# Block 0's first two v pieces moved between the turns of tiles 2 and 3, q1 and k1 computed whole behind them, the other v pieces spread anew

## The chip, the cores and the metric

The kernel runs on all 8 cores of one Trainium2 chip. Each core takes one sample of the batch (2048 tokens of 1024 numbers) and computes it alone; no core waits for another. The time is that of the slowest core in device microseconds (us), and a version is judged by the median of its runs. The engines are called as the profile calls them: PE (TensorE), DVE (VectorE), ACT (ScalarE), POOL (GpSimd) and SP (SyncE, which only issues transfers here).

## What is computed

A macaron layer: half a feed-forward, attention in chunks of 64 tokens, half a feed-forward.

```python
x = x + 0.5 * ffn(layernorm(x))            # "f1": complex product, W_real and W_imag 512x512
x = x + attn(layernorm(x))                 # q, k, v = h @ W_qkv; 16 heads of 64
x = x + 0.5 * ffn(layernorm(x))            # "f2": the same weights as f1

# attn, per chunk of 64 tokens and head
attn = softmax(where(mask, -65000, q @ k.T * SCALE))
out_local = attn @ v
cross = sigmoid(q . cum_k * SCALE)         # cum_k, cum_v: sums of chunk means before this chunk
out = out_local + 0.5 * cross * cum_v
return out @ W_out

# ffn, x split in halves real | imag
out_real = x_real @ W_real.T - x_imag @ W_imag.T + bias_real
out_imag = x_real @ W_imag.T + x_imag @ W_real.T + bias_imag
```

## The kernel before

The 2048 tokens of a core are 16 tiles of 128. Four tiles make a block, and attention runs block by block (`b` = 0 to 3). Every engine has a queue of its own, written out by hand, in which instructions run strictly in order; the engines meet only at semaphores. A wait at the head of an engine's queue therefore holds up all that stands behind it.

**Prologue.** PE builds the feed-forward weights, then computes f1 of tiles 0 to 3 in the order that the list `PRO` gives: "T" turns (transposes) a normalised tile for f1, "F" and "S" are f1's three matmul pieces, "L" turns the tile normalised for attention. PE's turns land in PSUM; ACT copies those of tiles 0 and 1 into `ln2t`, DVE those of tiles 2 and 3 (DVE also writes the normalised tile 3, line 903). While L2 and L3 are not there, `PRO` has half pieces: `qk_half(which, f, 0)` (line 522) computes q or k of a pair of heads for the first 256 tokens of the block, with 8 matmuls of 256 columns on line 530. So q0, k0 and q1 get first halves ahead of L2, and k1 behind L3; the second halves follow at the start of block 0.

**A block.** For `f` = 0 to 7, a pair of heads each, PE does `q_piece` (line 403), `scores(b, f - 1)` (line 443), `k_piece` (line 411), and from `f` = 2 on `v_piece(b, f - 2)` (line 422); a whole piece is 8 matmuls of 512 columns. v pieces 0 to 3 hold the first 512 columns of v for the tiles 0 to 3 of the block, 4 to 7 the second 512. So a v piece needs only one tile of `ln2t`. Behind `f` = 7 come `scores(b, 7)`, v6 and v7, the first piece of the f1 tile 4 (line 370), the gates (line 455), `chunk_sums` (line 465, it needs all v pieces in SBUF) and the two other pieces of that tile; then another f1 tile, the products with v (line 502), two more f1 tiles and the output product (line 392).

**The queues beside PE.** ACT copies each piece out of PSUM (lines 736, 743, 730), in the order in which PE makes them, and takes the exponentials (line 716). DVE sums k (line 939), takes the maximum and subtracts it (`soft_sub`, lines 930 and 932), sums and inverts (`soft_end`, lines 917 and 921). Behind the last k piece it first computes the running sums for the gates and then does `soft_sub(7)`; ACT copies v7 only after the exponential of unit 7. POOL scales the probabilities (`scale_p`, line 1042) once DVE has inverted the sums; `soft_end(0)` stands behind `soft_sub(1)` in DVE's queue. SP then transposes them (`turn_p`, line 1139), and the normalised f1 tiles (line 1132), by DMA.

**Weights.** POOL issues the loads, which convert from f32 to bf16, in this order: `load_qk(0)`, `load_v(0)`, `load_qk(1)` at the start, then, between its tile work of the prologue, `load_qk(2)`, `load_qk(3)`, `load_v(1)`, and four parts of the output weights from `f` = 1 on. Each is 1 MB in bf16 (the output parts half of that). Pieces q and k of `f` need `load_qk(f // 2)`; v0 to v3 need `load_v(0)`, v4 to v7 `load_v(1)`. Only block 0 waits for them:

```python
if b == 0 and f % 4 == 0:
    te.wait_ge(s_wl[4 + f // 4], 16)
```

**Banks.** `PIECES` lists all pieces in the order in which they complete; the four PSUM banks of `D` go round in that order, and `EMPTIED` says which semaphore count means that a bank is free again.

Of the kernel before, what the change touches and what calls it, by code (L numbers as in the profile page):

```python
# [17 lines left out]
NB = 4  # L18
# [27 lines left out]
PIECES = []  # L46
for _t in range(NS):
    PIECES += [("f1", _t, w) for w in ("r", "i", "s")]
for _b in range(NB):
    for _f in range(8):  # L50
        PIECES += [("q", _b, _f), ("k", _b, _f)]
        if _f >= 2:
            PIECES += [("v", _b, _f - 2)]
    PIECES += [("v", _b, 6), ("v", _b, 7)]
    for _k, _t in [FFN_A[_b], FFN_B[_b]] + FFN_C[_b]:
        PIECES += [(_k, _t, w) for w in ("r", "i", "s")]
    for _t in range(4 * _b, 4 * _b + 4):
        PIECES += [("w", _t, 0), ("w", _t, 1)]
    for _k, _t in FFN_D[_b]:
        PIECES += [(_k, _t, w) for w in ("r", "i", "s")]  # L60
# [51 lines left out]
for _b in range(NB):  # L112
    for _f in sorted(SIDE[_b]):
# [11 lines left out]


PRO = [("T", 0), ("T", 1), ("F", 0), ("S", 0), ("T", 2), ("F", 1), ("S", 1), ("T", 3), ("F", 2),
       ("S", 2), ("L", 0), ("F", 3), ("L", 1), ("S", 3), ("q", 0), ("k", 0), ("q", 1), ("L", 2),
       ("L", 3), ("k", 1)]
TURNS = [d for d in PRO if d[0] in "TL"]  # L130
TURN_AT = {d: k for k, d in enumerate(TURNS)}

# [41 lines left out]
def build_program():  # L174
# [11 lines left out]
    with ExitStack() as st:  # L186
# [167 lines left out]
        def _(te):  # L354
# [52 lines left out]
            def k_piece(b, f):  # L407
                d = ("k", b, f)
                empty_bank(d)
                for i in range(8):  # L410
                    mm = te.matmul(bank(d), wqk[:, 1, i, f * 128:f * 128 + 128], ln2t[:, i, :],  # L411
                                   start=i == 0, stop=i == 7)
                mm.then_inc(s_piece, 1)
# [121 lines left out]
            for what, t in PRO:  # L535
                if what in "qk":
                    te.wait_ge(s_la, 2)
                    qk_half(what, t, 0)
                    continue
                if what == "F":  # L540
                    te.wait_ge(s_te, t + 1)
                    if t == 0:

                        te.wait_ge(s_wd, 4)
                        te.wait_ge(s_wr, 4)
                    ffn_piece("f1", t, "r")
                    ffn_piece("f1", t, "i")
                    continue
                if what == "S":
                    te.wait_ge(s_ts, t + 1)  # L550
                    ffn_piece("f1", t, "s")
                    continue
                wait_norm(te, "n1" if what == "T" else "n2", t)
                if what == "T" and t < 2:

                    te.wait_ge(s_wr, t + 1)
                    te.wait_ge(s_set, 2)
                elif what == "T":
                    te.wait_ge(s_ts, t - 1)
                else:  # L560

                    te.wait_ge(s_ts, 3 + t % 2)
                src = stage[:, STAGED["n1" if what == "T" else "n2", t] % 3, :]
                for i in range(8):
                    mm = te.transpose(turn_ps(what, t)[:, i, :], src[:, i * 128:i * 128 + 128], idn[:])
                mm.then_inc(s_tp, 1)
                if what == "T":
                    for i in range(4):
                        for h in range(2):
                            o = h * 512 + i * 128  # L570
                            mm = te.matmul(sums_ps(t)[:, i, :], src[:, o:o + 128], idn[:],
                                           start=h == 0, stop=h == 1, skip_group_check=True)
                    mm.then_inc(s_tm, 1)

            for b in range(NB):
                if b == 0:
                    te.wait_ge(s_le, 2)
                    te.wait_ge(s_cst, 16)
                else:
                    for t in range(4 * b, 4 * b + 4):  # L580
                        te.wait_ge(s_tr[t], tr_count("n2", t))
                if b == 0:
                    qk_half("q", 0, 1)
                    qk_half("k", 0, 1)
                    qk_half("q", 1, 1)
                    scores(0, 0)
                    qk_half("k", 1, 1)
                else:
                    q_piece(b, 0)
                    k_piece(b, 0)  # L590
                for f in range(1, 8):
                    if b > 0 or f > 1:
                        q_piece(b, f)
                        scores(b, f - 1)
                        k_piece(b, f)
                    if f >= 2:
                        v_piece(b, f - 2)
                scores(b, 7)
                v_piece(b, 6)
                v_piece(b, 7)  # L600
                kind, t = FFN_A[b]
                wait_turned(kind, t)
                ffn_piece(kind, t, "r")
                gates(b)
                chunk_sums(b)
                ffn_piece(kind, t, "i")
                te.wait_ge(s_xp, XP_AT[kind, t])
                ffn_piece(kind, t, "s")
                prefix_sums(b)
                ffn_tile(*FFN_B[b])  # L610
                pv(b, 0)
                for kind, t in FFN_C[b]:
                    ffn_tile(kind, t)
                pv(b, 2)
                te.wait_ge(s_aev, 4 * b + 2)
                if b == 0:
                    te.wait_ge(s_wo, 64)
                for t in range(4 * b, 4 * b + 4):
                    out_tile(t)
                for kind, t in FFN_D[b]:  # L620
                    ffn_tile(kind, t)

        @block.scalar
        def _(sc):
# [84 lines left out]
            for b in range(NB):  # L709
# [14 lines left out]
                def evict_v(f):  # L724
# [4 lines left out]
                    half, i4 = f // 4, f % 4  # L729
                    sc.copy(v_sb[:, i4, half * 512:half * 512 + 512], bank(d)).then_inc(s_ev, 1)  # L730

                for f in range(8):
                    u = 8 * b + f
                    d = ("q", b, f)
                    sc.wait_ge(s_piece, PIECE_AT[d] + 1)
                    sc.copy(qT[:, f, :], bank(d)).then_inc(s_ev, 1)  # L736

                    d = ("k", b, f)
                    sc.wait_ge(s_piece, PIECE_AT[d] + 1)
                    if u >= 2:  # L740
                        sc.wait_ge(s_smm, u - 1)
                        sc.wait_ge(s_kred, u - 1)
                    sc.copy(kT[:, f % 2, :], bank(d)).then_inc(s_ev, 1)  # L743
                    if f >= 1:
                        exp_unit(f - 1)
                    if f >= 2:
                        evict_v(f - 2)
                    if 1 <= f < 7:
                        sc.wait_ge(s_exp, u)
                        seed(f - 1)  # L750
                    for which, t in SIDE[b].get(f, []):
                        normalise(which, t)
# [498 lines left out]
```

## Time and profile before

| | us |
|---|---|
| median of 3 runs | 367.46 |
| lowest, highest | 365.17, 368.06 |
| the profiled execution | 365.52 |
| its span (core 4, the slowest) | 364.0 |
| spans of the 8 cores | 362.3 to 364.0 |

The span runs from the first to the last instruction of a core; the profiled execution has 1.5 us around it. All times in the trace are counted from the start of the span of core 4, if no other core is named. A row of the timeline gives the start, the time until the last of its merged instructions ends, engine, line, operation, tile written <- tiles read, shapes and count; in brackets stands the idle time ahead of it and what ended it. Matmuls overlap: a piece of 8 matmuls of 512 columns shows 1.89 us but the next may start 1.73 us after it.

### The profile page before, as it was taken

The numbers are of one execution on the slowest core, as the hardware profiler recorded it, in microseconds if no ns is written. First come the engines' busy times: TensorE is split into PE (matmuls) and PEld (weight loads), VectorE is DVE, ScalarE is ACT, GpSimd is POOL, SyncE is SP. The second block draws the span as 40 slices with busy tenths as digits, with TensorE's granted clock in tenths as the row PEclk, the third lists the DMA queues.
The fourth block names the chain that finished last, engine by engine and source line by source line (L and its number), as shares of the span: only waits on it lengthen the run. The fifth ranks groups of instructions, "written<-read, shape, count | busy, mean of one in ns | idle before, by whom it ended". The sixth has DMA issues, their size and how long they took to land.

```text
span 364.0 us, 8505 instructions; the slowest of 8 cores (362.3 to 364.0 us)
## 1 busy us (share of the span) xinstructions
PE 341.4 (94%) x2748; PEld 164.8 (45%) x2792; DVE 245.8 (68%) x436; ACT 192.3 (53%) x373; POOL 199.1 (55%) x150
## 2 busy tenths in 40 slices
PE   4598899998999999999999999999999999999995
PEld 3455644444444444444444444444444444445442
DVE  3977587487544876684496867685396564685886
ACT  1885355545743664489233655479332658444450
POOL 6596169935211786669600786759700565930392
PEclk9999999999999999999999999999999999999999
DMA  7999999999646322316616292313607221324147
GB/s 172 281 219 161 136 150 168 129 179 139 160 67 224 71 55 52 59 32 74 100 20 241 45 181 53 73 32 59 115 2 259 39 51 32 74 43 176 31 90 287
DMA packets 79371, 41.23 MB, mean 113 GB/s; under 512 B 60384, under 2 KB 74976, under 8 KB 79328
## 3 DMA queue, kind: packets, MB, share of 16 engines
q1 hardware_dynamic: 64688, 32.03, 40.8%
q0 software_dynamic: 14496, 8.39, 18.8%
q8 instruction: 23, 0.38, 0.4%
q10 hardware_dynamic: 144, 0.26, 0.2%
q14 instruction: 20, 0.16, 0.2%
HBM read 25.99 MB, written 8.39 MB: 94 GB/s over the span
## 4 chain that ended last, share of the span: by engine, by line
PE 87%; DVE 4%; issue 3%; DMA 2%; ACT 1%; POOL 1%; DVEq 0%; SPq 0%; ACTq 0%; POOLq 0%
PE D L370 21%; PE D L422 15%; PE D L392 15%; PE D L411 15%; PE D L403 14%; DMA x_sb<-x_in 2%; PE D L530 1%; PE PVt L443 1%; PE SS L443 1%; DVE x_sb L832 1%; PE PVt L489 1%; POOL stage L1022 1%; PE PVt L455 1%; DVE bn L797 1%; PE PVt L502 1%
## 5 line engine op out<-in xcount | busy, mean ns | idle before, releaser
L1022 POOL TENSOR_SCALAR stage<-x_sb,negm,rstd 128x1024 bf16<-128x1024 f32 x39 | 46.7, 1197 | 76.5 <-ACT rstd L651 75.1
L1027 POOL TENSOR_TENSOR x_sb<-x_sb,bias_sb 128x1024 f32<-128x1024 f32 x32 | 75.3, 2353 | 21.4 <-ACT stage L672 17.3
L1042 POOL TENSOR_TENSOR P<-P,smr 128x512 bf16<-128x512 bf16 x32 | 33.4, 1043 | 50.8 <-DVE smr L921 50.8
L422 PE MATMUL D<-wv,ln2t 128*128 128x512 bf16 x249 | 59.0, 379 | 0.7 <-issue 0.5
L403 PE MATMUL D<-ln2t,wqk 128*128 128x512 bf16 x232 | 56.1, 379 | 0.6 <-issue 0.2
L411 PE MATMUL D<-ln2t,wqk 128*128 128x512 bf16 x232 | 55.2, 380 | 1.3 <-issue 1.3
L392 PE MATMUL D<-wo,qT 128*128 128x512 bf16 x248 | 54.8, 379 | 1.3 <-issue 0.8
L636 ACT ACTIVATE junk<-x_sb,negm 128x1024 bf16<-128x1024 f32 x28 | 32.2, 1149 | 20.4 <-DVE negm L813 20.4
L743 ACT CAST kT<-D 128x512 bf16<-128x512 f32 x32 | 18.8, 586 | 40.9 <-PE D L411 39.7
L392 PEld LDWEIGHTS D<-wo,qT 128*128 128x128 bf16 x256 | 24.8, 98 | 29.9 <-issue 0.2
L422 PEld LDWEIGHTS D<-wv,ln2t 128*128 128x128 bf16 x256 | 24.8, 98 | 29.4
L403 PEld LDWEIGHTS D<-ln2t,wqk 128*128 128x128 bf16 x240 | 23.4, 98 | 28.4 <-issue 0.2
L1035 POOL TENSOR_TENSOR lnf<-lnf 128x512 bf16<-128x512 bf16 x28 | 32.3, 1153 | 5.3 <-DMA lnf<-stage 5.3
L736 ACT CAST qT<-D 128x512 bf16<-128x512 f32 x32 | 18.6, 581 | 30.3 <-PE D L403 25.2
L864 DVE SCALAR_TENSOR_TENSOR x_sb<-D,x_sb 128x1024 f32<-128x1024 f32 x13 | 15.9, 1224 | 27.5 <-PE D L392 27.5
L832 DVE TENSOR_TENSOR x_sb<-D,x_sb 128x1024 f32<-128x1024 f32 x24 | 29.4, 1224 | 6.5 <-PE D L370 6.1
L370 PE MATMUL D<-wd,lnf 128*128 128x512 bf16 x128 | 33.8, 387 | 0.0
L370 PE MATMUL D<-wr,lnf 128*128 128x512 bf16 x125 | 32.9, 380 | 0.4 <-DVE x_sb L864 0.2
L370 PE MATMUL D<-ws,lnf 128*128 128x512 bf16 x118 | 31.5, 385 | 1.6 <-ACT lnf L679 0.7
L411 PEld LDWEIGHTS D<-ln2t,wqk 128*128 128x128 bf16 x240 | 21.3, 98 | 23.1
L939 DVE TENSOR_REDUCE ksum<-kT 128x8 f32<-128x512 bf16 x32 | 21.9, 685 | 12.9 <-ACT kT L743 11.9
L730 ACT CAST v_sb<-D 128x512 bf16<-128x512 f32 x32 | 18.7, 585 | 19.7 <-PE D L422 19.7
(119 smaller groups left out, 464.7 us busy)
## 6 DMA issues: line engine op xcount, KB each, us to landing
x_sb<-x_in SPq DMA_DIRECT2D x16, 512.0 KB, 7.9
y_out<-x_sb SPq DMA_DIRECT2D x15, 512.0 KB, 3.2
wqk<-w_qk POOLq DMA_DIRECT2D x4, 1024.0 KB, 25.1
wv<-w_v POOLq DMA_DIRECT2D x2, 1024.0 KB, 30.9
wo<-w_out POOLq DMA_DIRECT2D x4, 512.0 KB, 22.1
bias_sb<-bias_in SPq DMA_DIRECT2D x1, 512.0 KB, 11.5
PT<-P SPq DMA_TRANSPOSE x32, 2.5
lnf<-stage SPq DMA_TRANSPOSE x28, 3.1
```

Source lines behind the costliest of these rows:

```text
L370: mm = te.matmul(bank(d), lhs[:, at + i, :], w[:, i, :], start=i == 0, stop=i == 3)
L392: mm = te.matmul(bank(("w", t, h)), attT[:, i, t % 4 * 128:t % 4 * 128 + 128], wo[:, i, h * 512:h * 512 + 512], start=i == 0, stop=i == 7)
L403: mm = te.matmul(bank(d), wqk[:, 0, i, f * 128:f * 128 + 128], ln2t[:, i, :], start=i == 0, stop=i == 7)
L411: mm = te.matmul(bank(d), wqk[:, 1, i, f * 128:f * 128 + 128], ln2t[:, i, :], start=i == 0, stop=i == 7)
L422: mm = te.matmul(bank(d), ln2t[:, i, i4 * 128:i4 * 128 + 128], wv[:, i, half * 512:half * 512 + 512], start=i == 0, stop=i == 7)
L636: a_step.up(sc.activation(junk[:], xs(t), AF.Square, bias=negm[:, m], accum_out=ssq[:, m]))
L832: v.tensor_tensor(xs(t), ps, xs(t), ADD).then_inc(s_add, 1)
L939: v.tensor_reduce(ksum[:, f, 1:9].unsqueeze(2), kT[:, f % 2, :].rearrange("p (c k) -> p c k", k=64), axis=AX.X, op=ADD).then_inc(s_kred, 1)
L1022: g.tensor_scalar(stage[:, k % 3, :], xs(t), negm[:, m:m + 1], rstd[:, m:m + 1], ADD, MULT).then_inc(s_n[which], 1)
L1027: g.tensor_tensor(xs(t), xs(t), bias_sb[:], ADD).then_inc(s_b1 if which == "n1" else s_b3, 1)
L1035: g.tensor_tensor(lhs[:, 8:12], lhs[:, 0:4], lhs[:, 4:8], ADD).then_inc(s_xp, 1)
L1042: g.tensor_tensor(p3, p3, smr[:, u % 2].unsqueeze(2).broadcast_to((128, 8, 64)), MULT).then_inc(s_pn, 1)
```

## The change

The first two v pieces of block 0 go into the prologue, whole: v0 where q1's first half stood (behind k0's first half, ahead of L2), v1 where k1's first half stood (behind L3). q1 and k1 are then computed as whole pieces in the loop of block 0, as in the other blocks. The six other v pieces of block 0 go by the table `V_AT`: v2 behind k2, v3 behind k3, none behind k4, v4 behind k5, v5 behind k6, none behind k7, and v6 and v7 behind scores 7 as before. (Before: v0 to v5 behind k2 to k7.) `PIECES` has the same order, so the banks follow, and ACT copies v0 and v1 ahead of q0. The order of the other blocks, and all transfers and their order in the queues, stay.

```diff
+V_AT = [{2: 2, 3: 3, 5: 4, 6: 5}] + [{f: f - 2 for f in range(2, 8)} for _b in range(1, NB)]
+
 for _b in range(NB):
+    if _b == 0:
+        PIECES += [("v", 0, 0), ("v", 0, 1)]
     for _f in range(8):
         PIECES += [("q", _b, _f), ("k", _b, _f)]
-        if _f >= 2:
-            PIECES += [("v", _b, _f - 2)]
+        if _f in V_AT[_b]:
+            PIECES += [("v", _b, V_AT[_b][_f])]
     PIECES += [("v", _b, 6), ("v", _b, 7)]
...
-       ("S", 2), ("L", 0), ("F", 3), ("L", 1), ("S", 3), ("q", 0), ("k", 0), ("q", 1), ("L", 2),
-       ("L", 3), ("k", 1)]
+       ("S", 2), ("L", 0), ("F", 3), ("L", 1), ("S", 3), ("q", 0), ("k", 0), ("v", 0), ("L", 2),
+       ("L", 3), ("v", 1)]
...
+                if what == "v":
+                    v_piece(0, t)
+                    continue
...
                 if b == 0:
                     qk_half("q", 0, 1)
                     qk_half("k", 0, 1)
-                    qk_half("q", 1, 1)
-                    scores(0, 0)
-                    qk_half("k", 1, 1)
                 else:
                     q_piece(b, 0)
                     k_piece(b, 0)
                 for f in range(1, 8):
-                    if b > 0 or f > 1:
-                        q_piece(b, f)
-                        scores(b, f - 1)
-                        k_piece(b, f)
-                    if f >= 2:
-                        v_piece(b, f - 2)
+                    q_piece(b, f)
+                    scores(b, f - 1)
+                    k_piece(b, f)
+                    if f in V_AT[b]:
+                        v_piece(b, V_AT[b][f])
...
+                if b == 0:
+                    evict_v(0)
+                    evict_v(1)
...
-                    if f >= 2:
-                        evict_v(f - 2)
+                    if f in V_AT[b]:
+                        evict_v(V_AT[b][f])
```

## Rows read from the trace of the kernel before

**Rows 1.** The page: busy time of PE; shares of the chain that ended last.

```profile
PE 341.4 (94%) x2748; PEld 164.8 (45%) x2792; DVE 245.8 (68%) x436; ACT 192.3 (53%) x373; POOL 199.1 (55%) x150
PE 87%; DVE 4%; issue 3%; DMA 2%; ACT 1%; POOL 1%; DVEq 0%; SPq 0%; ACTq 0%; POOLq 0%
```

**Rows 2.** The timeline of PE around L2 and L3, from q0's first half on.

```profile
32.44 2.78 PE L530 MATMUL D<-ln2t,wqk 128*128 128x256 bf16 x24 [0.60 <-ACT ln2t L683]
35.59 0.61 PE L565 MATMUL SS<-idn,stage 128*128 128x128 bf16 x8 [0.37 <-POOL stage L1022]
37.20 0.61 PE L565 MATMUL PVt<-idn,stage 128*128 128x128 bf16 x8 [1.01 <-DVE stage L903]
...
38.86 2.78 PE L530 MATMUL D<-ln2t,wqk 128*128 128x256 bf16 x24 [0.18 <-issue]
...
43.40 1.67 PE L403 MATMUL D<-ln2t,wqk 128*128 128x512 bf16 x7 [0.21 <-issue]
```

**Rows 3.** The timeline of POOL: issue of the two halves of wv; first scaling.

```profile
6.35 0.89 POOL L1007 DMA_DIRECT2D wv<-w_v  x1
...
36.46 0.97 POOL L1007 DMA_DIRECT2D wv<-w_v  x1
48.67 1.04 POOL L1042 TENSOR_TENSOR P<-P,smr 128x512 bf16<-128x512 bf16 x1 [11.25 <-DVE smr L921]
```

**Rows 4.** DMA issues of 6 to 7 us: size, us from issue to landing.

```profile
wv<-w_v POOLq DMA_DIRECT2D x1, 1024.0 KB, 29.7
```

**Rows 5.** DMA issues of 36 to 38 us, the same columns.

```profile
wv<-w_v POOLq DMA_DIRECT2D x1, 1024.0 KB, 32.1
```

**Rows 6.** The timeline of PE in block 0 (v4, k7's end, v5) and early in block 1.

```profile
69.35 1.89 PE L422 MATMUL D<-wv,ln2t 128*128 128x512 bf16 x8
...
73.80 1.24 PE L411 MATMUL D<-ln2t,wqk 128*128 128x512 bf16 x5
74.88 1.89 PE L422 MATMUL D<-wv,ln2t 128*128 128x512 bf16 x8
...
113.81 1.89 PE L403 MATMUL D<-ln2t,wqk 128*128 128x512 bf16 x8
...
117.62 1.89 PE L403 MATMUL D<-ln2t,wqk 128*128 128x512 bf16 x8
```

**Rows 7.** The timeline of PE behind k7: v6 and v7, tile 4, chunk sums, products with v.

```profile
76.95 3.63 PE L422 MATMUL D<-wv,ln2t 128*128 128x512 bf16 x16
80.42 1.03 PE L370 MATMUL D<-ws,lnf 128*128 128x512 bf16 x3
...
81.82 0.61 PE L465 MATMUL PVt<-v_sb,cst 128*32 128x256 bf16 x16
82.36 1.04 PE L370 MATMUL D<-wd,lnf 128*128 128x512 bf16 x4
...
89.55 0.29 PE L502 MATMUL SS<-PT,v_sb 64*64 64x64 bf16 x12 [1.44 <-issue]
90.04 0.81 PE L370 MATMUL D<-ws,lnf 128*128 128x512 bf16 x3 [0.21 <-issue]
```

**Rows 8.** The timeline of ACT behind k7: copy of k7, copy of v7.

```profile
75.25 0.59 ACT L743 CAST kT<-D 128x512 bf16<-128x512 f32 x1 [1.61 <-PE D L411]
...
80.82 0.58 ACT L730 CAST v_sb<-D 128x512 bf16<-128x512 f32 x1
```

**Rows 9.** The timeline of DVE behind k7: `soft_sub(7)`.

```profile
79.48 0.70 DVE L932 TENSOR_TENSOR SS<-SS,smx 128x512 f32<-128x512 f32 x1
```

**Rows 10.** DMA queues of 52 to 56 us: packets, MB, share of 16 engines.

```profile
q0 software_dynamic: 983, 0.53, 115.3%
```

**Rows 11.** DMA queues of 64 to 68 us, the same columns.

```profile
q0 software_dynamic: 559, 0.32, 86.2%
q1 hardware_dynamic: 559, 0.14, 55.7%
```

**Rows 12.** The timeline of PE on core 6: first f1 piece behind the products with v.

```profile
87.93 1.02 PE L370 MATMUL D<-ws,lnf 128*128 128x512 bf16 x4
```

**Rows 13.** The timeline of PE early in the prologue: first turn, f1 of tiles 0 and 1.

```profile
11.91 1.01 PE L565 MATMUL SS<-idn,stage 128*128 128x128 bf16 x8 [3.84 <-POOL stage L1022]
...
18.02 1.91 PE L370 MATMUL D<-wd,lnf 128*128 128x512 bf16 x4
...
22.52 1.03 PE L370 MATMUL D<-wd,lnf 128*128 128x512 bf16 x4
```

## The prediction

> **What bounds the kernel now.** I read the page first. PE is busy for 94% of the span, and 87% of the chain that ended last is PE [rows 1]. So time can only come from two places: PE's few waits, or matmul time that goes away. The change removes no arithmetic; what it can win is the waits where it acts. The timeline of PE around the turns [rows 2] shows them: 0.37 us ahead of L2 (POOL's normalised tile 2), 1.01 us ahead of L3 (tile 3, written late by DVE), 0.18 us behind it. The half pieces also cost something: 24 matmuls of 256 columns take 2.78 us, so a half piece is 0.93 us and two are 1.86 us, against 1.73 us for a whole piece (v6 and v7 together take 3.46 us, from 76.95 to 80.42 us [rows 7]). If all else held, the change would win about 1.5 us: one half piece of work (0.87 us) goes ahead of L3, the 0.35 us of gaps behind L3 are covered, and q1 is 0.13 us and k1 0.13 us cheaper.
>
> But both moved v pieces need weights earlier, and so does v4. Therefore I next read when wv lands. Issue and landing of its first half: 6.35 + 29.7 = 36.05 us; of the second: 36.46 + 32.1 = 68.56 us [rows 3 to 5]. Before, v0 starts far behind the first, and v4 at 69.35 us [rows 6], only 0.8 us behind the second. The rest of the argument is what PE, in order, does about these two times.
>
> **Part 1, the prologue.** PE would reach v0 at 32.44 + 2 x 0.93 = 34.30 us [rows 2]. Its weights land at 36.05 us. A consumer starts about 0.2 us behind its release: k7's matmuls end at 75.04 us and ACT's copy starts at 75.25 us [rows 6, 8]. So v0 starts at 36.25 us, and PE has waited 1.95 us, with L2 and L3 behind v0 in its queue. Neither turn then waits: the tile for L3 was ready by 37.20 us [rows 2], and PE comes to L3 at 38.43 us. From v0's start on it is a sum: v0 1.73, L2 and L3 0.45 each, v1 1.73, two second halves 1.86, q1 1.73, scores 0 with their mask 0.56, k1 1.73; together 10.24 us, so q2 starts at 46.5 us. Before, q2 started at 43.40 us [rows 2] without v0 and v1, which with 2 x 1.73 makes 46.86 us. The prologue therefore gives back 0.36 us of the 1.5 us. ACT's two copies of v0 and v1 lie in its idle time there. PE's wait is hidden by nothing; if the weights were there, it would be the full 1.5 us.
>
> **Part 2, v4 and its weights.** The step with a v piece takes 5.53 us (v4 to v5, 69.35 to 74.88 us) and without one 3.81 us (113.81 to 117.62 us) [rows 6]. Behind q2 come two steps with v (v2, v3), one without (q4, k4) and q5, scores 4, k5: 46.5 + 11.06 + 3.81 + 3.81 = 65.2 us is when PE reaches v4. Before, 18 pieces lay ahead of v4 (q and k of 0 to 6, v0 to v3), now 16 do (q and k of 0 to 5, v0 to v3), so v4 asks for its weights 4.15 us earlier than at 69.35 us. They land at 68.56 us if nothing in the DMA queues changes. Does it? The weight loads (queue q0) share the engines with SP's transposes (q1). Before the transposes crowd in, q0 moves 0.53 MB in 4 us; among them 0.32 MB in 4 us, with as many packets of q1 as of q0 [rows 10, 11]. The first transposes follow POOL's scaling at 48.67 us [rows 3], which waits for DVE behind scores 1, which stands directly behind q2; so they come later by 46.5 - 43.4 = 3.1 us. In these 3.1 us q0 moves up to 3.1 x (0.133 - 0.080) = 0.16 MB more, worth 1.2 us at the free rate and 2.1 us at the crowded one. The bounds are 0 and 2.1 us; I take 1.2 us, because before the crowd the rate is the free one. So the weights land at 67.4 us, v4 starts at 67.6 us, and PE has waited 2.4 us (3.5 us with nothing gained). Behind v4 in PE's queue stand q6, scores 5 and all else. ACT, DVE and POOL only catch up in that time.
>
> The Trainium skill (DMA: Bandwidth & Descriptors, Queues, rings and completion order) says that each DMA engine goes round its queues by packets. The equal counts of 559 and 559 agree [rows 11].
>
> **Part 3, the end of the block.** From v4's start to k7's end it is v4 1.73, a step with v 5.53 and one without 3.81, 11.07 us: k7 ends at 78.65 us, where it ended at 74.88 us (v5's start) before [rows 6]. That is +3.8 us. Had v4 not waited, it would still be +1.4 us, for one v piece more now lies ahead of k7 (+1.73) with 0.36 us won. Whether that piece is got back behind k7 decides this part. There, scores 7 now come directly behind k7 and must wait for ACT's copy: it ended at 75.84 us, 0.96 us behind k7 [rows 8]. PE idles 1.0 us where v5 stood. Then scores 0.25, v6 and v7 3.46, tile 4's first piece 0.95 and the gates 0.45 us: PE reaches the chunk sums 6.1 us behind k7. They need the copy of v7, which ACT makes behind the exponential of unit 7, which waits for DVE's `soft_sub(7)`; that ended at 80.18 us, 5.3 us behind k7, and the copy at 81.40 us, 6.5 us behind it [rows 8, 9]. This chain hangs on k7's copy, not on scores 7, so it does not get shorter. The chunk sums start at 6.6 us behind k7, where it was 81.82 - 74.88 = 6.94 us [rows 6, 7]. Only 0.34 us of the 1.73 us come back. Sum so far: +3.76 - 0.34 = +3.4 us. All later blocks take the same time.
>
> **Part 4, a stall that may go.** Ahead of the last 12 products with v, PE stood 1.44 us with nothing that the profile names, and 0.21 us more ahead of the next piece [rows 7]; core 6 has no such stall and starts this piece at 87.93 us instead of 90.04 us [rows 7, 12]. It fell into the time of most crowded DMA queues, and I read it as instructions that come late. Now the place is passed over 3 us later, when the output weights are in and SP has caught up. It can stay (0) or go (-1.65 us); I take half, -0.8 us.
>
> **Sum.** -0.36 + 1.73 + 2.4 - 0.34 - 0.8 = +2.6 us. Against the profiled execution's own 365.52 us this is 368.1 us; the median of the runs lies 1.94 us above that execution, so I forecast 367.46 + 2.6 = 370.1 us, 0.7% slower. With its own bounds (landing 68.56 us and the stall kept: +4.6; landing 66.5 us and the stall gone: +0.9) this case runs from 368.4 to 372.1 us.
>
> **Rivals.**
>
> *The weights for v4 come in time* (the waits at v4 and v0 are small). Then the sum is -0.36 + 1.73 - 0.34 - 0.8 = +0.2 us, 367.7 us; with v0's wait gone too, 366.5 us. This ends as not slower. It takes wv's second half to land by 65.0 us instead of 68.56 us. Against it: even the upper bound of what the queues free is 2.1 us. For it: landing times differ by core and run. Chance 0.15.
>
> *The queues free nothing and the stall stays.* +3.4 + 1.2 = +4.6 us, 372.1 us: the wait of 3.5 us at v4, from rows 5 in full. It decides over 1% as soon as the landing is above 67.6 us with the stall kept. Chance 0.25.
>
> *PE slows behind its wait.* Four matmuls of 512 columns took 1.70 us to the next start early in the prologue (from 18.02 us) and 0.87 us later (from 22.52 us) [rows 13]: 0.425 and 0.217 us for 512 columns, the two levels 1.2 and 2.4 GHz. Slow matmuls were seen behind 3.84 us of idleness, though PE had not yet run fast before that. If the 2.4 us at v4 bring the lower level back, a piece costs 1.73 us more; one to two pieces at that level give +1.7 to +3.5 us on top of the forecast, 371.8 to 373.6 us. Against it: the stalls of 1.4 us here bring no slow matmuls. Chance 0.08.
>
> The Trainium skill (TensorE: Matmul & The Clock Gate, Why this matters for your kernels) warns that idle gaps between bursts of matmuls put the array back to the lower clock. That is this rival; no row here shows such a fall in mid-kernel.
>
> *All of the 1.5 us is kept* and the stall of part 4 goes: at most 3.1 us faster, 364.3 us. It needs both weight halves early and a shorter chain behind k7. Chance 0.02.
>
> The forecast itself has 0.50.
>
> **How the numbers follow.** The range that leaves out 2 in 10 runs from 367.4 us (the first rival) to 372.9 us (the second, and half of the third). Two measurements of this kernel tell 1% apart, 3.7 us: slower means above 371.1 us. That is the second and third rival nearly in full and a sixth of the forecast, 0.37. Faster by over 1% is 0.03, the rest, 0.60, lies within.
>
> **What would show it.** In the timeline of PE: v0 waits for the DMA of wv for about 2 us and L2 and L3 for nothing; q2 starts near 46.5 us; v4 waits 2 to 3.5 us for the DMA of wv; scores 7 wait 1 us for ACT's kT; the chunk sums wait half a microsecond for ACT's v_sb. The prediction is wrong if v4 does not wait, if wv lands in the trace at another time than 66.5 to 68.6 us, or if another engine's wait grows between tile 4 and block 1.

## The result, and the profile after

The changed kernel takes 368.4 us (median of 20 runs) against 366.98 us for the kernel before (median of 20 runs beside it). The ratio is 1.0046, with a 95% interval from 1.0025 to 1.0067: slower by 1.7 us (0.9 to 2.5 us). Runs in which one die ran at a lower clock and over 1% longer are left out of all ratios and means over runs here, but not of the two medians. The profiled execution took 368.31 us; its slowest core is core 1 with a span of 366.8 us.

The page of the changed kernel, busy time and chain (they answer to [rows 1]); line numbers have moved by up to 6 (lines 403, 411, 422, 443 of before are 407, 415, 426, 447):

```profile
PE 348.0 (95%) x2776; PEld 163.4 (45%) x2776; DVE 245.8 (67%) x436; ACT 192.1 (52%) x373; POOL 198.9 (54%) x150
...
PE 80%; DMA 10%; DVE 3%; issue 2%; POOL 2%; ACT 2%; DVEq 0%; SPq 0%; ACTq 0%; POOLq 0%
PE D L374 20%; PE D L396 15%; PE D L426 13%; PE D L407 13%; PE D L415 12%; DMA wv<-w_v 8%; DMA x_sb<-x_in 2%; POOL stage L1028 1%; PE PVt L493 1%; PE PVt L447 1%; PE SS L447 1%; PE PVt L506 1%; PE SS L506 1%; ACT junk L639 1%; PE PVt L469 1%
```

The chain that ended last now runs through the load of wv, where it was PE before. PE's busy time is 6.6 us longer than on the page before, with no arithmetic added and 16 matmuls fewer. Most of that is no real work: on core 4 of the kernel before, 44 matmul records are missing (2748 matmuls beside 2792 weight loads), and their time with them. Over the eight cores the mean busy time goes only from 344.5 to 345.1 us. What is real on core 1 are slow matmuls, as its timeline of PE shows (it answers to [rows 2, 6, 7]):

```profile
32.37 2.09 PE L534 MATMUL D<-ln2t,wqk 128*128 128x256 bf16 x16 [0.60 <-ACT ln2t L686]
35.30 1.89 PE L426 MATMUL D<-wv,ln2t 128*128 128x512 bf16 x8 [0.85 <-DMA wv<-w_v]
37.03 0.61 PE L572 MATMUL SS<-idn,stage 128*128 128x128 bf16 x8
37.47 0.61 PE L572 MATMUL PVt<-idn,stage 128*128 128x128 bf16 x8
...
45.42 1.89 PE L407 MATMUL D<-ln2t,wqk 128*128 128x512 bf16 x8
...
62.59 1.90 PE L415 MATMUL D<-ln2t,wqk 128*128 128x512 bf16 x8
66.75 2.57 PE L426 MATMUL D<-wv,ln2t 128*128 128x512 bf16 x8 [2.26 <-DMA wv<-w_v]
69.11 2.94 PE L407 MATMUL D<-ln2t,wqk 128*128 128x512 bf16 x8
...
72.23 1.90 PE L415 MATMUL D<-ln2t,wqk 128*128 128x512 bf16 x8
...
77.76 1.90 PE L415 MATMUL D<-ln2t,wqk 128*128 128x512 bf16 x8
80.70 0.32 PE L447 MATMUL SS<-kT,qT 64*64 64x64 bf16 x16 [1.04 <-ACT kT L749]
...
86.16 0.62 PE L469 MATMUL PVt<-v_sb,cst 128*32 128x256 bf16 x16 [0.17 <-ACT v_sb L733]
...
92.10 0.45 PE L506 MATMUL SS<-PT,v_sb 64*64 64x64 bf16 x32
92.48 1.04 PE L374 MATMUL D<-ws,lnf 128*128 128x512 bf16 x4
```

Read from the top: v0 waits for the DMA of wv, both turns wait for nothing, q2 starts at 45.42 us, v4 waits 2.26 us for wv, scores 7 idle 1.04 us for ACT's copy of k7, the chunk sums 0.17 us for the copy of v7. At the products with v all 32 matmuls go through without the stall of [rows 7]. What stands out is between 66.75 and 72.23 us: v4 takes 2.36 us to the next piece instead of 1.73 us, and q6 with its scores 3.12 us instead of 2.07 us (from 56.71 to 58.78 us two steps earlier). The stretches of 2 us on core 1 (columns: stretch, length and busy time of PE, PEld, DVE, ACT, POOL, granted clock, DMA share, GB/s) say why:

```profile
66.00:68.00 2.00, 1.25 (x6) 0.66 (x7) 0.79 (x2) 0.00 (x0) 2.00 (x2) 0.95 1.37 179
68.00:70.00 2.00, 2.00 (x7) 0.62 (x5) 0.00 (x0) 0.59 (x2) 1.68 (x3) 0.50 1.37 183
70.00:72.00 2.00, 2.00 (x11) 0.63 (x9) 0.00 (x0) 0.49 (x1) 1.85 (x2) 0.70 1.38 188
```

The granted clock is 0.50 behind the wait, 1.2 instead of 2.4 GHz. It costs 0.63 + 1.05 = 1.7 us. The Trainium skill (TensorE: Matmul & The Clock Gate, Why this matters for your kernels) has that an idle gap between bursts sends the array to the lower clock; core 1 agrees, with the 0.50 behind 2.26 us of idleness; that not every wait of this length does it is shown in the last section.

Issue (timeline of POOL, core 1) and landing (DMA issues of 5.9 to 7 us and of 32 to 39 us, core 1) answer to [rows 3 to 5]: wv lands at 6.78 + 28.4 = 35.2 us and at 36.39 + 30.2 = 66.6 us.

```profile
6.78 0.88 POOL L1013 DMA_DIRECT2D wv<-w_v  x1
...
36.39 0.97 POOL L1013 DMA_DIRECT2D wv<-w_v  x1
50.51 1.04 POOL L1048 TENSOR_TENSOR P<-P,smr 128x512 bf16<-128x512 bf16 x1 [13.15 <-DVE smr L927]
```
```profile
wv<-w_v POOLq DMA_DIRECT2D x1, 1024.0 KB, 28.4
```
```profile
wv<-w_v POOLq DMA_DIRECT2D x1, 1024.0 KB, 30.2
```

Behind k7 ACT waits for DVE's subtraction as before and copies v7 last; the timeline of ACT on core 1 (it answers to [rows 8]):

```profile
84.94 0.60 ACT L719 ACTIVATE P<-SS 128x512 bf16<-128x512 f32 x1 [1.41 <-DVE SS L938]
85.43 0.58 ACT L733 CAST v_sb<-D 128x512 bf16<-128x512 f32 x1
```

Core 1 is not like all the others. Core 3 did not wait at v4, but 3.08 us at v0, and its clock fell there; timeline and stretch of core 3:

```profile
36.58 2.45 PE L426 MATMUL D<-wv,ln2t 128*128 128x512 bf16 x8 [3.08 <-DMA wv<-w_v]
38.82 1.06 PE L572 MATMUL SS<-idn,stage 128*128 128x128 bf16 x8
```
```profile
38.00:40.00 2.00, 2.00 (x15) 1.45 (x14) 0.01 (x1) 0.59 (x1) 0.00 (x0) 0.50 1.30 152
```

The eight cores of one profile say more than the slowest one. For each core I took from PE's timeline the time from q0's first half to the chunk sums, the waits for wv, and the unnamed stall around the products with v (waits put down to "issue" of over 0.3 us); the table has means over the eight cores, in us, and counts cores with a granted clock of under 0.95 from 33 to 45 or 64 to 80 us.

```
kernel                     q0 to        wait   wait   unnamed  clock     q0 of block 0  span
                           chunk sums   at v0  at v4  stall    fell on   to q0 of 1
before                     49.73        -      0      0.75     0 cores   77.45          363.14
changed                    52.19        1.84   0.65   0.09     4         79.06          364.64
e1 other weights v4        51.36        1.98   0      0.16     3         78.32          364.45
e2 other weights v0, v1    56.03        0.51*  4.67   0.09     7         82.90          369.20
e3 other weights both      49.36        0.48*  0      0.49     0         76.81          363.68
e4 v late                  50.01        2.02   0.02   0.18     2         77.16          363.15
e5 changed again           52.93        2.15   0.83   0.09     5         79.86          365.94
e6 v late, filled          49.71        0.56   0.04   0.53     0         77.54          363.44
e7 v5 behind k7            52.30        2.08   1.61   0.09     5         79.17          365.30
e8 half q1 and v           49.90        0.64   0.16   1.20     1         78.46          364.18
e9 load order              52.05        2.06   0      0.17     2         79.05          364.76
e10 loop part only         55.38        -      2.84   0.09     7         82.32          367.54
e11 one part of wo         50.25        -      0      0.00     0         77.18          362.85
e12 v late again           49.69        1.93   0      0.09     2         76.56          362.36
* L3's wait for its tile; there is none for wv
```

Two waits have no column of their own. In the kernel before, q2 waited for its weights (wqk) on cores 0, 1 and 6, 0.28 us in the mean of eight; in the changed kernel PE comes to q2 later, and no core waits there. Timeline of PE, kernel before, core 1:

```profile
42.87 1.89 PE L403 MATMUL D<-ln2t,wqk 128*128 128x512 bf16 x8 [1.21 <-DMA wqk<-w_qk]
```

And in e9, q6 waits for wqk on six cores, 0.75 us in the mean. In e1, the profile puts 2.64 us of idle time ahead of v0 on core 2 down to L3's tile; it is counted as v0's wait.

Between q0 of block 1 and the end all kernels take the same (means of 253.6 to 254.1 us). So all that the change does is in block 0. It adds 2.46 us up to the chunk sums, the smaller stall takes 0.66 us off, some 0.2 us come off elsewhere, and 1.6 us are left at block 1; the ratio says 1.7 us.

The row "before" can be set only with care beside rows from other chips. The mean of the eight spans over the runs of the kernel before is 365.3 us on the chip of group 1, 365.2 us in group 2 and 363.5 us in group 3, against 363.14 us in its one profile. On the first two chips the kernel before was thus 2 us longer than this row; no profile of it was taken there, so where these 2 us lie stays open. The rows of a group can be compared with each other; against the kernel before, the ratios count.

### The profile page after: what moved, and what is told of

It reads as the page before. It is cut to its first block, busy times and chain, and to the rows that moved or that the text cites. A ratio compares the mean times of both kernels' runs of the same rounds, so it can differ in the third digit from the quotient of the medians.

```text
span 366.8 us, 8513 instructions; the slowest of 8 cores (362.2 to 366.8 us)
## 1 busy us (share of the span) xinstructions
PE 348.0 (95%) x2776; PEld 163.4 (45%) x2776; DVE 245.8 (67%) x436; ACT 192.1 (52%) x373; POOL 198.9 (54%) x150
## 4 chain that ended last, share of the span: by engine, by line
PE 80%; DMA 10%; DVE 3%; issue 2%; POOL 2%; ACT 2%; DVEq 0%; SPq 0%; ACTq 0%; POOLq 0%
PE D L374 20%; PE D L396 15%; PE D L426 13%; PE D L407 13%; PE D L415 12%; DMA wv<-w_v 8%; DMA x_sb<-x_in 2%; POOL stage L1028 1%; PE PVt L493 1%; PE PVt L447 1%; PE SS L447 1%; PE PVt L506 1%; PE SS L506 1%; ACT junk L639 1%; PE PVt L469 1%
## 5 line engine op out<-in xcount | busy, mean ns | idle before, releaser
L426 PE MATMUL D<-wv,ln2t 128*128 128x512 bf16 x256 | 60.5, 382 | 3.1 <-DMA wv<-w_v 3.1
L407 PE MATMUL D<-ln2t,wqk 128*128 128x512 bf16 x248 | 59.6, 384 | 0.0
L415 PE MATMUL D<-ln2t,wqk 128*128 128x512 bf16 x248 | 58.9, 380 | 0.0
L396 PE MATMUL D<-wo,qT 128*128 128x512 bf16 x256 | 55.9, 379 | 0.2
L407 PEld LDWEIGHTS D<-ln2t,wqk 128*128 128x128 bf16 x248 | 24.5, 99 | 30.4 <-issue 2.4
L1041 POOL TENSOR_TENSOR lnf<-lnf 128x512 bf16<-128x512 bf16 x28 | 32.3, 1153 | 3.8 <-DMA lnf<-stage 3.8
L374 PE MATMUL D<-ws,lnf 128*128 128x512 bf16 x128 | 33.7, 387 | 0.3 <-issue 0.3
L838 DVE TENSOR_TENSOR x_sb<-D,x_sb 128x1024 f32<-128x1024 f32 x24 | 29.4, 1224 | 4.8 <-PE D L374 4.4
L415 PEld LDWEIGHTS D<-ln2t,wqk 128*128 128x128 bf16 x248 | 22.0, 98 | 23.8
```

The source lines that it names most:

```text
L374: mm = te.matmul(bank(d), lhs[:, at + i, :], w[:, i, :], start=i == 0, stop=i == 3)
L396: mm = te.matmul(bank(("w", t, h)), attT[:, i, t % 4 * 128:t % 4 * 128 + 128], wo[:, i, h * 512:h * 512 + 512], start=i == 0, stop=i == 7)
L407: mm = te.matmul(bank(d), wqk[:, 0, i, f * 128:f * 128 + 128], ln2t[:, i, :], start=i == 0, stop=i == 7)
L426: mm = te.matmul(bank(d), ln2t[:, i, i4 * 128:i4 * 128 + 128], wv[:, i, half * 512:half * 512 + 512], start=i == 0, stop=i == 7)
L838: v.tensor_tensor(xs(t), ps, xs(t), ADD).then_inc(s_add, 1)
L1041: g.tensor_tensor(lhs[:, 8:12], lhs[:, 0:4], lhs[:, 4:8], ADD).then_inc(s_xp, 1)
```

## The experiments

Three groups of four, each on one chip beside runs of the kernel before; the three groups ran on different chips.

**Group 1: which wait, and where do the v pieces belong.** Theory W: the two waits for wv, and the clock behind them, are the loss. Rivals: the loss is made behind k7; or only the prologue's wait matters.

e1, no wait at v4:

```diff
-                half, i4 = f // 4, f % 4
+                half, i4 = (0 if b == 0 else f // 4), f % 4      # v_piece; s_wl[5] is awaited in block 1
```

> The changed kernel, but v4 to v7 of block 0 multiply by the first half of wv instead of the second, so v4 has no wait for the second half (block 1 waits for it instead; the v of the second 512 columns in block 0 is therefore another one). Theory W (PE's two waits for wv, and the lower clock behind them, carry the loss): the wait at v4 is gone, that at v0 stays (1 to 3 us by core), k7 ends about 2 us earlier on the cores that waited at v4; the kernel is within 1 us of the kernel before. Rival E (the loss is made behind k7: scores 7 idle for 1 us and the chunk sums wait for ACT, and the waits for wv only take the place of other waits): no gain over the changed kernel, 1.5 to 2 us above the kernel before.

Measured: ratio to the kernel before 0.9952 (0.9935 to 0.9969). The wait at v4 is gone on all cores. On core 3 of this run v0 waits 1.23 us, and the next wait of PE is that of scores 7:

```profile
36.01 1.89 PE L428 MATMUL D<-wv,ln2t 128*128 128x512 bf16 x8 [1.23 <-DMA wv<-w_v]
77.31 0.32 PE L449 MATMUL SS<-kT,qT 64*64 64x64 bf16 x16 [1.04 <-ACT kT L751]
```

That is 1.8 us faster than before, more than the 1 us that W allowed; rival E is out. Not all of this is due to the edit: by the traces e1 takes 0.83 us less than the changed kernel up to the chunk sums (51.36 us, 52.19 us), and the rest comes with the chip, as said under the table.

e2, no wait at v0:

```diff
-                                   wv[:, i, half * 512:half * 512 + 512], start=i == 0, stop=i == 7)
+                                   (wqk[:, 0:2, i, 0:256] if b == 0 and f < 2
+                                    else wv[:, i, half * 512:half * 512 + 512]),
+                                   start=i == 0, stop=i == 7)
```

> The changed kernel, but v0 and v1 of block 0 multiply by the first columns of q's and k's weights, which are there, so v0 does not wait for wv (v2 does; v0 and v1 are therefore other numbers). Theory W: L2 and L3 come 1 to 2 us earlier, but wv's second half does not, so v4 waits longer by as much (2 to 3.5 us on every core) and more cores get the lower clock behind it (0.50 granted, +1.5 us): 0 to 1.5 us slower than the changed kernel, 2 to 4 us above the kernel before. Rival P (the wait in the prologue is the loss): 1 to 2 us faster than the changed kernel, equal to the kernel before.

Measured: 1.0096 (1.0066 to 1.0126), 3.5 us slower than before. PE gets to v4 earlier and waits there, 6.13 us on core 1, and 7 of 8 cores fall to the lower clock. Timeline of core 1 and its stretch from 69 to 73 us:

```profile
69.24 3.57 PE L426 MATMUL D<-wv,ln2t 128*128 128x512 bf16 x8 [6.13 <-DMA wv<-w_v]
```
```profile
69.00:73.00 4.00, 3.76 (x9) 1.31 (x10) 0.00 (x0) 0.10 (x1) 3.29 (x2) 0.50 1.36 183
```

Rival P is out: taking the prologue's wait away makes the kernel slower as long as v4 stands where it does. The fall is longer here than in the changed kernel: on core 1, v4 and q6 with its scores take 6.5 us, 2.7 us more than at full clock.

e3, both edits together:

> Both of the edits above together: no wait for wv in block 0 at all. Theory W: the prologue's gain of 1.5 us is there, one v piece more ahead of k7 costs 1.73 us, 0.34 us come back behind k7, and the unnamed stall of PE at the products with v stays away: 0.1 to 1.0 us faster than the kernel before, 2 to 3 us faster than the changed kernel, and the granted clock is 1.00 in every window of block 0. Rival E: 1.5 us above the kernel before.

Measured: 0.9922 (0.9892 to 0.9951), 2.9 us faster than before; W's sign, and more than its 1.0 us. Every core takes 49.3 to 49.5 us to the chunk sums. The clock is 1.00 everywhere. The 1.04 us ahead of scores 7 are still there: they do not come from the waits for wv. The traces say less than the ratio: up to the chunk sums it is 0.37 us less than in the profile before. On one chip, e3 takes 2.0 us less than e1 up to there (49.36 us, 51.36 us).

e4, the loop's v pieces late:

```diff
-V_AT = [{2: 2, 3: 3, 5: 4, 6: 5}] + ...
+V_AT = [{4: 2, 5: 3, 6: 4, 7: 5}] + ...
```

> The changed prologue (v0, v1 between the turns), but the loop's v pieces late: v2 behind k4, v3 behind k5, v4 behind k6, v5 behind k7. PE reaches v4 at about 69.0 us, behind the landing of wv's second half at 66 to 68 us, and scores 7 stand behind v5 again. Theory W: no wait at v4, no idle time ahead of scores 7; k7 ends at 74.5 us instead of 74.9 us: 0.3 to 1 us faster than the kernel before, on cores where the wait at v0 brings the lower clock up to 1.7 us more than that. Rival (where the v pieces of the loop stand does not matter, PE is full anyway): as the changed kernel, 1.5 to 2 us above the kernel before.

Measured: 0.9935 (0.9909 to 0.9961), 2.4 us faster than before, again more than the traces show against the profile of another chip. No core waits over 0.2 us at v4. Two cores still lose their clock at v0; timeline and stretch of core 3:

```profile
36.68 2.36 PE L426 MATMUL D<-wv,ln2t 128*128 128x512 bf16 x8 [2.88 <-DMA wv<-w_v]
38.83 1.06 PE L572 MATMUL SS<-idn,stage 128*128 128x128 bf16 x8
```
```profile
38.00:42.00 4.00, 4.00 (x24) 2.59 (x23) 1.39 (x2) 0.59 (x1) 0.00 (x0) 0.58 1.27 144
```

**Group 2: the clock, the end of the block, a better prologue.**

e5, the changed kernel again:

> The changed kernel itself, once more, beside the others of this group, so that they stand against it on one chip. Theory W: as on record, 0.2 to 0.7% above the kernel before if waits for wv at v4 fall on some cores only; PE waits at v0 1 to 3 us on all cores, and on a few cores the granted clock falls to 0.50 behind a wait. Rival (the first comparison was one chip's accident): within 0.2% of the kernel before or below it.

Measured: 1.0028 (0.9998 to 1.0059). It agrees with 1.0046, though this comparison alone would not exclude zero. Waits and falls are those of the first profile (5 cores fell).

e6, the late version with discarded matmuls ahead of v0's wait:

```diff
+                    if f == 0:
+                        for i in range(8):
+                            te.matmul(bank(d), ln2t[:, i, 0:128], wqk[:, 0:2, i, 0:256],
+                                      start=True, stop=True, skip_group_check=True)
                     te.wait_ge(s_wl[4 + f // 4], 16)
```

> The version with the v pieces late in the loop, plus 8 matmuls of 512 columns whose result is thrown away, ahead of v0's wait for wv (1.73 us of work in the place of idle time; nothing that is used changes). Theory C (part of the cost of the wait is the clock that falls behind it): the granted clock stays 1.00 from 34 to 42 us on all cores, where 2 of 8 cores had 0.79 before, and the time of the slowest core is 0 to 1 us below that of the late version, with less spread. Rival (only the wait counts): v0 starts up to 0.8 us later on the cores that waited under 1.7 us, and the time is equal or up to 0.8 us longer than that of the late version.

Measured: 0.997 (0.9939 to 1.0001). The idle time at v0 shrinks to 0.56 us in the mean and the clock stays at 1.00 on all eight cores (0.98 us on core 0, and 1.00 from 34 to 42 us). Up to the chunk sums it takes 49.71 us, the late version 50.01 and 49.69 us. So filling keeps the clock, but wins no time that this can tell: the unnamed stall took 0.53 us. On the time itself the run is inconclusive, as e4 ran on another chip.

```profile
36.30 1.67 PE L430 MATMUL D<-wv,ln2t 128*128 128x512 bf16 x7 [0.98 <-DMA wv<-w_v]
```
```profile
34.00:42.00 8.00, 7.02 (x53) 4.27 (x52) 2.34 (x5) 2.11 (x5) 2.49 (x3) 1.00 1.22 135
```

e7, only v5 moved, behind k7:

```diff
-V_AT = [{2: 2, 3: 3, 5: 4, 6: 5}] + ...
+V_AT = [{2: 2, 3: 3, 5: 4, 7: 5}] + ...
```

> The changed kernel with v5 behind k7 instead of k6. Theory W with its third part: scores 7 no longer idle for 1.04 us; k7 ends 1.73 us earlier, and with it the chain k7's copy, soft_sub(7), exponential of unit 7, copy of v7; v7's matmuls end at the same place, so the chunk sums start about 1.4 us earlier than in the changed kernel: 1.0 to 1.5 us faster than that. Rival (PE's order behind k7 does not matter, as only the sum of PE's work counts): within 0.3 us of the changed kernel.

Measured: 1.0017 (0.9991 to 1.0043) beside 1.0028 for the changed kernel: by the ratios the two can't be told apart. The trace can. On cores without a fall of the clock, the time to the chunk sums less the two waits for wv is 47.55, 47.54 and 47.33 us here (cores 1, 4, 6) and 48.78, 48.72, 48.99 and 49.01 us in the changed kernel (cores 2, 4, 5, 6): 1.4 us less, as expected. In this profile the cores waited 0.8 us longer at v4 than in e5's, which ate half of it. Timeline of core 4: v5 stands where PE idled, and neither scores 7 nor the chunk sums wait.

```profile
77.77 1.89 PE L426 MATMUL D<-wv,ln2t 128*128 128x512 bf16 x8
79.59 0.32 PE L447 MATMUL SS<-kT,qT 64*64 64x64 bf16 x16
...
84.70 0.61 PE L469 MATMUL PVt<-v_sb,cst 128*32 128x256 bf16 x16
```

e8, the late version with q1's half ahead of L2 and v0 behind it:

```diff
-       ... ("q", 0), ("k", 0), ("v", 0), ("L", 2), ("L", 3), ("v", 1)]
+       ... ("q", 0), ("k", 0), ("q", 1), ("L", 2), ("v", 0), ("L", 3), ("v", 1)]
...
+    if _d == ("v", 0, 1):
+        _at += 3
```

> The late version, with the prologue q0, k0, q1 as first halves, L2, then v0, L3, v1; q1's second half follows in the loop, and v1 takes v0's bank. Theory W: PE comes to v0 at about 36.05 us, when its weights land, so it waits 0 to 1.2 us instead of 1 to 3 us and the clock does not fall; v1 waits up to 0.5 us for ACT's copy of v0; q2 starts 0.8 us earlier than in the late version: 0.5 to 1.2 us faster than that, 0.3 to 0.6% below the changed kernel and about 1% below the kernel before. Rival: the end of block 0 hangs on another engine, and nothing is gained over the late version.

Measured: 1.0 (0.997 to 1.003): W's number fails, and the rival is right. The prologue did what it should: v0 waits 0.64 us in the mean, v1 0.38 us for v0's copy on core 4, and its q2 starts at 45.59 us, 13.4 us behind q0. But then the block's end hangs on the transposes. Timeline of PE, then of ACT, core 4:

```profile
38.84 1.89 PE L428 MATMUL D<-wv,ln2t 128*128 128x512 bf16 x8 [0.38 <-ACT v_sb L738]
...
82.38 0.62 PE L471 MATMUL PVt<-v_sb,cst 128*32 128x256 bf16 x16 [1.43 <-ACT v_sb L738]
```
```profile
81.17 0.60 ACT L724 ACTIVATE P<-SS 128x512 bf16<-128x512 f32 x1 [2.67 <-DMA PT<-P]
```

The exponential of unit 7 waits 2.67 us for a buffer of `P` that SP's transpose still reads, and v7's copy and the chunk sums wait behind it. The unnamed stall is also back, 1.20 us in the mean. The prologue's gain is thus lost at two later places.

**Group 3: the order of the loads, the other half of the change, the stall, and the late version again.**

e9, `load_v(1)` ahead of `load_qk(3)`:

> The changed kernel with wv's second half loaded ahead of the last part of q's and k's weights. Theory W (PE waits at v4 because its weights are last of six in the queue): no wait at v4, but q6, which PE reaches 1.7 us later, waits 0 to 2 us for its own; the waits above 60 us shrink by 0.5 us in the mean over the cores, and the time is 0 to 0.3% below the changed kernel's. Rival (the whole queue is late, the order is no matter): the same wait, now at q6 or still at v4, and the same time.

Measured: 1.0026 (1.0003 to 1.0049). No core waits at v4; wv's second half lands at 58.0 us in the mean instead of 65.7 us. On core 0 q6 waits instead:

```profile
68.73 1.89 PE L407 MATMUL D<-ln2t,wqk 128*128 128x512 bf16 x8 [1.82 <-DMA wqk<-w_qk]
```

Q6 waits on six cores, 0.75 us in the mean, where v4 waited 0.65 us in the changed kernel (0.83 us in e5). W had expected 0.5 us less waiting above 60 us; the rival, the same wait now at q6, fits better. The ratio can't be told from 1.0046: the order of the last two loads only moves the wait.

e10, the loop's part alone, on the kernel before:

```diff
+V_AT = [{f: f - 1 for f in range(1, 7)}] + [{f: f - 2 for f in range(2, 8)} for _b in range(1, NB)]
...
-                    if f >= 2:
-                        v_piece(b, f - 2)
+                    if f in V_AT[b]:
+                        v_piece(b, V_AT[b][f])
```

> The kernel before, with its half pieces in the prologue, but every v piece of block 0 one step earlier: v0 behind k1, v4 behind k5, v5 behind k6, none behind k7. Theory W: PE reaches v4 at about 65.5 us and waits 1 to 3 us for wv; scores 7 idle 1.0 us; the chunk sums come 2.5 to 4 us later than in the kernel before: 2 to 3.5 us slower than that, 0.6 to 0.9%. Rival P (the prologue's wait at v0 makes the loss): as the kernel before, within 0.2%.

Measured: 1.015 (1.0127 to 1.0174), 5.5 us slower. The sign is W's, the size is not: I had expected 0.6 to 0.9% and had left out the clock. PE waits 2.84 us at v4 in the mean, and 7 of 8 cores fall. Timeline of core 2 and its stretch from 70 to 74 us:

```profile
69.00 1.01 PE L423 MATMUL D<-wv,ln2t 128*128 128x512 bf16 x2 [3.32 <-DMA wv<-w_v]
...
72.36 3.07 PE L404 MATMUL D<-ln2t,wqk 128*128 128x512 bf16 x8
```
```profile
70.00:74.00 4.00, 3.78 (x10) 1.36 (x9) 0.00 (x0) 1.08 (x2) 2.58 (x2) 0.50 1.22 163
```

e11, only one of four output parts loaded, on the kernel before:

```diff
-                    if b == 0 and 1 <= f < 5:
-                        load_wo(f - 1)
+                    if b == 0 and f == 1:
+                        load_wo(0)
```

> The kernel before, but only the first of the four parts of the output weights is loaded, and the output product reads that part for all its columns (its result is therefore another one; PE's work is the same). Theory F (the unnamed stall of PE around the products with v is instructions that come late through crowded DMA queues): the stall, 0.6 to 1.8 us on five of eight cores of the kernel before, mean 0.75 us, is under 0.3 us in the mean, and the kernel is 0.5 to 1.5 us faster. Rival (the stall is PE's own): it stays at 0.6 to 0.9 us in the mean.

Measured: 0.9956 (0.9941 to 0.9972), 1.6 us faster, and no core has the unnamed stall; PE goes from the products with v to the next piece with 0.16 us between them on core 4:

```profile
88.16 0.45 PE L503 MATMUL SS<-PT,v_sb 64*64 64x64 bf16 x32
88.77 0.81 PE L370 MATMUL D<-ws,lnf 128*128 128x512 bf16 x3 [0.16 <-issue]
```

So the stall hangs on these three loads. Whether it is their traffic in the DMA queues or POOL's work of issuing them, e11 does not separate. That it is instructions that come late stays argued: in e3, with fewer matmuls ahead, it moved behind the products with v (1.63 us ahead of line 374's second piece on core 4), but no row names the fetch.

e12, the late version again:

> The late version once more (v0 and v1 in the prologue, v2 to v5 behind k4 to k7), to see whether it beats both kernels again: 0.3 to 0.8% faster than the kernel before, no wait at v4 above 0.3 us, and wherever the wait at v0 is above 2 us a chance of the lower clock behind it. Rival (its first result was chance): within 0.2% of the kernel before.

Measured: 0.9964 (0.9945 to 0.9983). With e4 that makes two chips on which it is faster than the kernel before, by 0.65 and 0.36%, and by the ratios it is faster than the changed kernel (1.0046 and 1.0028). It is the fastest version here that leaves nothing of the computation out.

## Why the prediction was right, and where it was not

The forecast was +2.6 us (370.1 us), slower, within the 1% that can't be told in three runs; it came out as +1.7 us (0.9 to 2.5 us), 368.4 us. The sign and the two waits came out. That the number did too is in part luck: with the mean wait of 0.65 us at v4 in the place of 2.4 us, the same sum gives +0.9 us, and the fall of the clock, which the sum left out, brings it to +1.7 us.

**Part 1, the prologue: right, but for one small wait.** PE's wait at v0 was forecast at 1.95 us and is 1.84 us in the mean (0.85 to 3.08 us by core). The turns wait for nothing. Without any wait for wv (e3) block 0 takes 0.37 us less than before to the chunk sums; forecast was -1.46 + 1.73 - 0.34 = -0.1 us. The difference is the wait for q2's weights in the kernel before, 0.28 us in the mean: the forecast was worked out on core 4, which had no such wait.

**Part 2, the wait at v4: right mechanism, wrong size.** The term was 2.4 us. Measured: 2.26 us on core 1, but 0.65 us in the mean, and none on four cores. There are two reasons. Where v0 waited long or the clock fell, PE came to v4 late enough (e2 shows the reverse: with v0's wait gone, v4 waits 4.67 us, though part of that is a later landing, 32.3 us from issue in the mean), so the two waits are one budget that I had worked out for one core only. And the landing of wv's second half differs by chip and core: from issue it took 31.4 us in the mean before and 29.9 us after. The step that later transposes let the weights land 1.2 us earlier (bounds 0 and 2.1 us) has one clean comparison: on the chip of group 3, e10 and e11 (first scaling at 49.0 and 48.6 us) took 31.8 and 31.5 us to land, e12 (51.4 us) 29.4 us. That is about the upper bound. On the other two chips kernels with late transposes took 31 to 32 us, so the level of a chip counts as much.

**Part 3, behind k7: right.** Scores 7 idle 1.04 us (1.0 forecast); on core 1 k7's matmuls end at about 79.5 us and the chunk sums start 6.66 us behind (6.6 forecast, 6.94 before); e7 gives back 1.4 us, which is the 1.73 - 0.34 us of the sum.

**Part 4, the stall: right in size, by luck in part.** -0.8 us was a half between two bounds; the mean went from 0.75 to 0.09 us. e11 shows that it goes when three of the loads are left out; that crowded queues delay the instructions stays a reading.

**The term that was missing: the clock.** I gave it 0.08, as a rival behind v4 only. It happened on 4 of 8 cores, three times at v0. Cores with a fall take 50.52 us to the chunk sums less their waits, cores without 48.88 us: 1.6 us each, the price that one piece at half rate gives. Over the eight cores that is 0.8 us, and on the slowest core, which sets the time, 1.7 us. The stalls of 1.4 us in [rows 7] were no evidence against it, since they are shorter than the waits that the change itself made. It also explains e10, where the falls were longer on two cores (2.8 us on core 2, from v4's start to k6's, against the same two steps at full clock; 1.7 us in the mean over eight cores): 1.39 + 2.84 us of waits + 1.7 - 0.28 us (no wait at q2) is 5.65 us, and so much later are its chunk sums.

The parts add up for the changed kernel too: -0.37 us (e3), 1.84 - 0.48 us (v0's wait takes the place of L3's), 0.65 us at v4 and 0.8 us of clock are +2.44 us, against +2.46 us measured.

Why did +2.46 us in the mean become only +1.7 us? 0.66 us is the stall of before that went away, because PE now passes the place later.

What stays open: why the same kernel's landing times differ between chips (the late version took 32.0 us in group 1 and 29.4 us in group 3), and what decides between two waits of like length whether the clock falls.

## What to carry to other kernels

A piece of work moved into a gap brings its own inputs' due time with it: before moving it, set the time at which PE will reach it against issue plus landing of its weights, for every piece that moves up behind it too. Here the gap of 1.5 us was real: e3 is 0.37 us ahead although a piece more ahead of k7 costs it 1.39 us, which makes 1.76 us, and 0.28 us of them are q2's wait. But the loop's other pieces had to move later, not earlier: the same prologue with v2 and v3 two steps later and v4 and v5 one step later is 0.36 to 0.65% faster than before, and the loop part alone costs 1.5%. And look at all cores of the profile: the slowest one showed a wait of 2.26 us that four of the eight cores did not have.

## What was not expected of the hardware

The granted clock dropped from 1.00 to 0.50 behind waits of 2.01 us (core 1 of e1) and 2.18 us (core 0 of the changed kernel), and in e8 even behind 1.82 us (core 6, with 0.37 us of idleness ahead of L2 just before). But it need not: core 4 of e12 idled 3.61 us at v0 and went on at full speed, at 1.00 in the next stretch.

```profile
36.59 1.67 PE L426 MATMUL D<-wv,ln2t 128*128 128x512 bf16 x7 [3.61 <-DMA wv<-w_v]
```
```profile
38.00:42.00 4.00, 4.00 (x38) 2.83 (x36) 1.29 (x2) 1.33 (x3) 0.00 (x0) 1.00 1.28 150
```

The idle time alone does not settle it. In the changed kernel a fall cost 1.6 us, and behind the longer waits of e2 and e10 up to 2.8 us, so it can double the price of a wait of 2 us. And a load of 1 MB as last of six took from 29.4 to 32.3 us from its issue, in the means of the runs.
